# A fused mixture-of-experts stage: stationary weights in the up-projections

**Profile.** How to read it: one execution, slowest core, us unless ns; L and a number is a source line. 1 busy time by engine, 2 the same in 40 slices (tenths; PEclk the granted TensorE clock), 3 DMA queues, 4 the chain that set the end, 5 groups by cost and what they waited for, 6 DMA issues and landing times.

```text
span 3233.3 us, 43945 instructions
## 1 busy us (share of the span) xinstructions
PE 2959.5 (92%) x11164; PEld 1851.9 (57%) x11164; DVE 2757.9 (85%) x2074; ACT 2302.6 (71%) x5804; POOL 2762.6 (85%) x1184
## 2 busy tenths in 40 slices
PE   5899999999999999999999999999999997389998
PEld 4555555565566556555555555555555554256665
DVE  1999999999999999999999999999999999733232
ACT  4778878777777777787777787777787776434443
POOL 3999999999999999999999999999999998433433
PEclk7999999999999999999999999999999999689999
DMA  5333333333333333333333333333333322312221
GB/s 163 115 126 132 132 131 121 124 122 131 130 130 109 123 123 121 127 131 131 129 130 125 131 131 128 123 124 118 128 131 132 124 106 103 76 50 62 61 62 49
DMA packets 72410, 375.30 MB, mean 116 GB/s; under 512 B 17739, under 2 KB 42885, under 8 KB 55493
## 3 DMA queue, kind: packets, MB, share of 16 engines
q1 hardware_dynamic: 63748, 351.30, 31.2%
q0 software_dynamic: 8512, 22.46, 2.4%
HBM read 343.01 MB, written 30.71 MB: 116 GB/s over the span
## 4 chain that ended last, share of the span: by engine, by line
PE 37%; DVE 33%; issue 14%; ACT 12%; POOL 2%; DVEq 1%; DMA 0%; ACTq 0%; SPq 0%; POOLq 0%
DVE da_ps L1115 21%; PE y_ps L958 10%; PE misc L899 7%; ACT da_ps L776 6%; DVE dbu_s L1115 6%; PE up_ps L1039 4%; DVE hc L1126 4%; PE y_ps L953 4%; PE dn_ps L1064 3%; PE up_ps L1045 3%; POOL dbu_s L546 1%; PE misc L911 1%; PE misc L928 1%; PE y_ps L970 1%; PE at_ps L1055 1%
## 5 line engine op out<-in xcount | busy, mean ns | idle before, releaser
L546 POOL TENSOR_TENSOR dbu_s<-rows_bc,du 128x1644 f32<-128x1644 f32 x512 | 1727.1, 3387 | 35.0 <-POOL hp L558 26.7
L776 ACT ACTIVATE da_ps<-delta,a_neg 128x274 f32<-128x274 f32 x3072 | 1340.9, 479 | 401.0 <-DVE hc L1126 316.1
L1115 DVE TENSOR_TENSOR_SCAN da_ps<-da_ps,dbu_s 128x825 f32<-128x825 f32 x704 | 1313.7, 1866 | 61.2 <-ACT da_ps L776 61.1
L958 PE MATMUL y_ps<-hc,ident 128*128 128x512 f32 (+1 forms) x2816 | 1163.4, 544 | 66.1 <-DVE hc L1126 66.0
L958 PEld LDWEIGHTS y_ps<-hc,ident 128*128 128x128 f32 x2816 | 534.1, 199 | 561.5 <-issue 415.5
L1126 DVE TENSOR_TENSOR hc<-da_ps,rows_bc 128x822 f32<-128x822 f32 x704 | 714.7, 1015 | 75.0 <-PE y_ps L958 2.8
L1115 DVE TENSOR_TENSOR_SCAN dbu_s<-da_ps,dbu_s 128x825 f32<-128x825 f32 x320 | 597.2, 1866 | 12.8 <-ACT da_ps L776 12.8
L558 POOL TENSOR_TENSOR hp<-dbu_s,rows_bc 128x822 f32<-128x822 f32 x320 | 569.8, 1781 | 35.8 <-DVE dbu_s L1115 35.7
L953 PE MATMUL y_ps<-hp,ident 128*128 128x512 f32 (+1 forms) x1280 | 504.6, 516 | 0.0
L953 PEld LDWEIGHTS y_ps<-hp,ident 128*128 128x128 f32 x1280 | 249.8, 195 | 209.6 <-issue 166.3
L899 PE MATMUL misc<-hx,inT 96*128 96x274 f32 x1152 | 281.6, 399 | 2.1 <-DVE diag_d L1095 1.5
(11 more groups left out here) (154 smaller groups left out, 3047.4 us busy)
## 6 DMA issues: line engine op xcount, KB each, us to landing
rows_bc<-bc_rows SPq DMA_DIRECT2D x128, 2192.0 KB, 8.9
xt<-in_patches SPq DMA_DIRECT2D x32, 591.0 KB, 3.8
h<-h_s SPq DMA_DIRECT2D x32, 222.8 KB
xh<-h SPq DMA_DIRECT2D x32, 222.8 KB
rows<-xh SPq DMA_DIRECT2D x32, 148.5 KB
rows<-xh SPq DMA_DIRECT2D x32, 147.0 KB
rows_bc<-in_w_head SPq DMA_DIRECT2D x1, 4096.0 KB, 12.1
rows<-xh SPq DMA_DIRECT2D x32, 115.5 KB
```

The source lines that it names most:

```text
L546: gp.tensor_tensor(dbu_s[:, s:s + 2, :, 1:LP], b_all[k][:, n:n + 2, :].unsqueeze(2).to_broadcast([128, 2, J, L]), du[:, k, :, :].unsqueeze ...
L776: e = act.activation(da_ps[:, u % 2, LP * j + 1:LP * j + LP], delta[:, k, j, :], ACT.Exp, scale=a_neg[:, J * k + j, n:n + 1])
L958: mm = pe.matmul(y_ps[:, a:b], ident[:, :], hc[:, (dve_units(0, u) + 2 * ND * p) % RING, a:b], start=False, stop=last)
L1115: dve.tensor_tensor_scan(o, a, b, 0.0, ALU.mult, ALU.add).then_inc(scan_ok, 1)
```

**Old kernel.**

- time, median of 3 runs: 3237.0 us (3236.95 to 3238.73)
- profiled execution: its time, its span: 3235.09 us, 3233.3 us
- granted TensorE clock, mean: 0.944
- busy over the span: PE 92%, POOL 85%, DVE 85%, ACT 71%, PEld 57%
- stage of the experts: first up-projection at 2848.2 us, last at 3214.2 us

**Reference program.**

```python
h = tok(x)                                   # patches -> tokens, 32 x 197 x 192
h = concatenate([h, txt], axis=1)            # 32 x 274 x 192
h = h + attn(layernorm(h))                   # selective scan in two directions
h = h + ffn(layernorm(h))

# ffn: top-1 routing over 8 experts, DIM = 192, HID = 512, all float32
route = softmax(hidden @ router_w + router_b)
max_prob, max_ind = max(route), argmax(route)
for e in range(8):
    oe = silu(x @ w1[e]) * (x @ w2[e]) @ w3[e]      # tokens of expert e
out = out.astype(bfloat16) * max_prob
```

**Modification.** The two operands of the up-projections change places. The expert's weights become the stationary operand, in pieces of 128 hidden channels, and the transposed tokens (128 columns) move. The result in PSUM then has the hidden channels on the partitions and the tokens in the columns, which is the layout in which the down-projection takes it as its stationary operand. The transposes of the activations, their copy by ScalarE and their PSUM bank go away, and the down-projection of t-1 follows in the same turn as the up-projection of t. ScalarE copies the expert's head weights (128 x 1024) beside the rest weights (128 x 512), two tiles ahead; TensorE waits for both before the up-projection.

```diff
+        head = [sb(s3, f"head{p}", [128, 2, HID]) for p in range(2)]
         rest = [sb(s3, f"rest{p}", [128, HID]) for p in range(2)]
...
-        actT = [sb(s3, f"actT{p}", [128, HC, 128]) for p in range(2)]
...
-        at_ps = ps(ps3, "at_ps", [128, 512])
...
-            def rest_copy(t):
+            def weights_copy(t):
 
                 e = act.value_load(texp_i[0:1, t:t + 1], min_val=0, max_val=E - 1)
                 if t >= 2:
                     act.wait_ge(up_ok, t - 1)
+                act.activation(head[t % 2][:, :, :], wh_s[:, :, bass.ds(e, 1), :].rearrange("p a o h -> p a (o h)"), ACT.Copy)
                 act.activation(rest[t % 2][:, :], wr_s[:, bass.ds(e, 1), :].rearrange("p o h -> p (o h)"), ACT.Copy)\
-                   .then_inc(rest_ok, 1)
+                   .then_inc(weights_ok, 1)
...
-            for t in range(NX + 1):
+            for t in range(NX):
...
                     xsT_copy(t + 2)
-                    rest_copy(t + 2)
-                if t >= 1:
-                    act.wait_ge(actT_ps, t)
-                    if t >= 3:
-                        act.wait_ge(dn_ok, t - 2)
-                    act.activation(actT[(t - 1) % 2][:, :, :], at_ps[:, :].rearrange("p (a b) -> p a b", a=HC), ACT.Copy)\
-                       .then_inc(actT_ok, 1)
+                    weights_copy(t + 2)
...
-            for t in range(NX + 2):
+            for t in range(NX + 1):
                 if t < NX:
-                    e = expert_of(t)
                     pe.wait_ge(xsT_ok, t + 1)
+                    pe.wait_ge(weights_ok, t + 1)
                     if t >= 2:
                         pe.wait_ge(act_ok, t - 1)
                     for n in range(2):
-                        pe.matmul(up_ps[:, t % 2, n, :], xsT[t % 2][:, n, :],
-                                  wh_s[:, n, bass.ds(e, 1), :].rearrange("p o h -> p (o h)"), start=True, stop=False)
-                    pe.wait_ge(rest_ok, t + 1)
-                    for c in range(2):
+                        for c in range(HC):
+                            q = slice(128 * c, 128 * c + 128)
+                            pe.matmul(up_ps[:, t % 2, n, q], head[t % 2][:, n, q], xsT[t % 2][:, n, :],
+                                      start=(c == 0), stop=False)
+                    for c in range(HC):
                         for n in range(2):
-                            r, q = slice(DR - DR * n, 2 * DR - DR * n), slice(HID // 2 * c, HID // 2 * c + HID // 2)
-                            mm = pe.matmul(up_ps[:, t % 2, n, q], xsT[t % 2][r, 1 - n, :],
-                                           rest[t % 2][r, q], start=False, stop=(c == 1))
+                            r, q = slice(DR - DR * n, 2 * DR - DR * n), slice(128 * c, 128 * c + 128)
+                            mm = pe.matmul(up_ps[:, t % 2, n, q], rest[t % 2][r, q], xsT[t % 2][r, 1 - n, :],
+                                           start=False, stop=(c == HC - 1))
                     mm.then_inc(up_ok, 1)
                 if t + 2 < NX:
                     transpose_x(t + 2)
-                if 1 <= t <= NX:
+                if t >= 1:
+                    e = expert_of(t - 1)
                     pe.wait_ge(act_ok, t)
                     if t >= 2:
-                        pe.wait_ge(actT_ok, t - 1)
+                        pe.wait_ge(ys_ok, t - 1)
                     for c in range(HC):
-                        mm = pe.transpose(at_ps[:, 128 * c:128 * c + 128], act_s[(t - 1) % 2][:, 128 * c:128 * c + 128],
-                                          ident[:, :])
-                    mm.then_inc(actT_ps, 1)
-                if t >= 2:
-                    e = expert_of(t - 2)
-                    pe.wait_ge(actT_ok, t - 1)
-                    if t >= 3:
-                        pe.wait_ge(ys_ok, t - 2)
-                    for c in range(HC):
-                        mm = pe.matmul(dn_ps[:, 0:D], actT[t % 2][:, c, :],
+                        mm = pe.matmul(dn_ps[:, 0:D], act_s[(t - 1) % 2][:, 128 * c:128 * c + 128],
                                        w3_s[:, c, bass.ds(e, 1), :].rearrange("p o h -> p (o h)"),
                                        start=(c == 0), stop=(c == HC - 1))
                     mm.then_inc(dn_ok, 1)
...
                     if t >= 2:
-                        dve.wait_ge(actT_ps, t - 1)
+                        dve.wait_ge(dn_ok, t - 1)
                     dve.tensor_tensor(act_s[t % 2][:, :], g1[t % 2][:, :], up_ps[:, t % 2, 1, :], ALU.mult).then_inc(act_ok, 1)
-                if t >= 2:
-                    v = t - 2
+                if t >= 1:
+                    v = t - 1
```

More of the change, by code:

```diff
@@ L251, in early_fusion_kernel @@
         g1_ok = sem("g1_ok")
-        rest_ok = sem("rest_ok")
+        weights_ok = sem("weights_ok")
         act_ok = sem("act_ok")
-        actT_ps = sem("actT_ps")
-        actT_ok = sem("actT_ok")
         dn_ok = sem("dn_ok")
@@ L842, in rest_copy @@
                     act.wait_ge(up_ok, t - 1)
+                act.activation(head[t % 2][:, :, :], wh_s[:, :, bass.ds(e, 1), :].rearrange("p a o h -> p a (o h)"), ACT.Copy)
                 act.activation(rest[t % 2][:, :], wr_s[:, bass.ds(e, 1), :].rearrange("p o h -> p (o h)"), ACT.Copy)\
-                   .then_inc(rest_ok, 1)
+                   .then_inc(weights_ok, 1)
             act.wait_ge(w3_in, 16 * W3_DMAS)
             act.wait_ge(idx_ok, 4)
-            rest_copy(0)
-            rest_copy(1)
+            weights_copy(0)
+            weights_copy(1)
             xsT_copy(0)
             xsT_copy(1)
-            for t in range(NX + 1):
+            for t in range(NX):
                 if t < NX:
```

**Outcome.** New time over old: 0.9903, so faster.

The changed kernel takes 3204.57 us (median of 4 executions, 3200.66 to 3207.8), against 3236.97 us for the kernel before (4 executions, 3230.79 to 3238.73). The ratio is 0.9903, with a 95% interval of 0.9886 to 0.992: the kernel is 26 to 37 us faster.

A forecast was written before the change was run, and what follows sets the result against it. It took TensorE to set the pace: a tile of 1.74 + 1.08 + 0.28 + 1.31 = 4.41 us, 0.48 less, times 76 is 36 us; with 4 us taken off the gain, 3205 us, 3195 to 3229 in 8 cases of 10.

The forecast's parts named there:

- the gain of a tile: Expert stage, TensorE: a tile takes 4.41 us, 0.48 less; times 76 that is 36 us.
- 4 us taken off beforehand: Whole gain: reduced by 4 us because weight loads as long as the matmuls (0.11 us each) may not hide fully.
- TensorE sets the pace: Expert stage: head projections start 4.89 us apart with no gap before any matmul; the other engines have slack.
- The 64-row part stays parallel: 64-row up-projections: row halves still work in parallel, so 16 pieces take 8 x 0.11 plus 0.2 overhead, 1.08 us.
- The rival: 64-row up-projections: loads no longer overlap, 16 take 1.74 us, a tile 5.07, the kernel 3251 us; slower had chance 0.09.
- The head copy stays off the path: ScalarE: new head copy takes 1.06 us, 2.7 us of work in all, under 4.4; weights copied about two tiles ahead.
- The head: Head projections on TensorE: 16 pieces of 128 columns, each with its own load, take 1.74 us against 1.81.
- The edges: Stage ends: tail loses some 2 us; longer copies at the start and wider wait before up-projections give about as much back.

**Why the prediction was right.**

The forecast was 3205 us, faster; measured 3204.57. The direction, the bound and the mechanism held. The agreement to half a microsecond is luck: the gain of a tile was put 0.14 us too high, 11 us over the stage, and three things made up for it, 4 us taken off beforehand for another reason, 4 us gained at the two ends of the stage where nothing was forecast, and 3.5 us from outside the stage.

**The main cause.** The kernel is faster because TensorE, which sets the pace of the expert stage before and after, no longer transposes the activations: 0.43 us of 4.89 in each of 76 tiles. With the four transposes alone put back into the changed kernel, unread by anybody, it took 3237.1 us, the time of the kernel before (ratio 1.0007, 0.9997 to 1.0016). With the old up-projections and no transposes (another computation of the same size) it took 3200.07 us against 3235.01. A tile grew by 0.43 us with the transposes back and was 0.44 shorter than before without them; the exchange of the operands costs 0.10, so that 0.34 is left.

**TensorE sets the pace.** Held: no gap before its matmuls near 3005 us in either kernel, and tiles of 4.89 and 4.55 us that are the sum of its parts.

**The 64-row part stays parallel: 1.08 us forecast.** Held: 1.09. The 0.2 us of overhead that the forecast took over from the old part is there too: the second pair of records starts 0.21 us after the first instead of 0.11, and the transposes behind start 0.20 us after the last pair. The rival, that the 64-row loads no longer overlap and the kernel goes to 3251 us, names a real danger, and the order of the loops decides it. With the loops exchanged, so that the four matmuls of one half of the rows come ahead of the four of the other, the part took 1.64 us, and the kernel 3249.82. That is near the rival's 3251, but not for its reason: by the distances between the records the halves still overlap, and the second starts 0.55 us late. The order in the changed kernel alternates halves, as the old one did. The Trainium skill, page "TensorEngine Tiling (Array Packing)", section "Tiling Modes", says that different tiles of the array can load and multiply in parallel; the trace of the changed kernel agrees, with two 64-row loads that start together at 3003.31 us.

**The head copy stays off the path.** Held: with the copy made twice the kernel took 3202.86 us at an unchanged tile of 4.55 us. ScalarE's silu, xsT copy and two weight copies are 2.7 us of work in a tile; with a second head copy 3.7 us, which still fits. With one head copy, the weights of a tile are ready 3.4 us before its up-projection starts.

**The head: 1.74 us forecast, 1.88 measured.** This term was mis-sized, and with it the gain of a tile (0.48 forecast, 0.34 measured). The pieces' own rate was nearly right, 0.11 us each. But the 1.81 us of the old head are the distance to the start of the 64-row part, so they include the crossing to it, while 16 times the distance between transposes includes none. Without the 64-row matmuls the new head fills 1.78 us instead of 1.88, and the old one 1.72 instead of 1.81: the crossing costs 0.09 to 0.10 in both forms. I compared a price with the crossing to one without it, and that is 0.10 of the 0.14 us; the other 0.04 is that a piece takes 0.111 us and not 0.109. Over 76 tiles 0.14 us is 11 us, 8 of them the crossing. The 4 us that the forecast took off were meant for loads that hide badly; at 0.002 us a piece, 3 us at most can be put down to them. The same page and section of the Trainium skill state that a change of the tiling mode drains TensorE; that fits the crossing, though the runs show only its cost and not its mechanism.

**The edges.** Forecast: 2 us gained at the tail, as much given back at the start, and 4 us taken off for loads that hide badly. Measured in the profiled executions: the tail after the last head projection is 3.5 us shorter, the first two tiles are 0.6 us shorter, and 73 tiles give 24.8 us. The stage as a whole is 28.9 us shorter, against 32 forecast. The gain at the start goes with TensorE's granted clock, which rose sooner there: the up-projections of the first tile took 1.6 us less. In the kernel with two head copies, where the clock rose late as in the kernel before, the first two tiles took 10.0 us, against 9.4 before and 8.8 in the changed kernel.

**The rest.** The medians differ by 32.4 us, 3.5 more than the stage gives. The stage starts at 2842.6 us in the profiled execution of the changed kernel and at 2848.2 in that of the kernel before, after identical work; in the profiled executions of four variants with that same work ahead of the stage it starts between 2843.1 and 2849.2. This spread covers the difference, and 28.9 us lies inside the interval of the ratio (26 to 37 us). I take the change to be worth about 29 us; the runs do not settle it more closely.

**What to carry to other kernels.**

Where a product is transposed only to become the stationary operand of the next, let the weights be stationary in the first product: its result then comes out in the layout that the second wants. Here the same number of columns moved, in pieces of 128 instead of 512, at 0.10 us more a tile, and 0.43 us of transposes went away. This pays where TensorE sets the pace, as it did here. Let matmuls of half the rows alternate between the halves, each half with a PSUM bank of its own as here (1.09 us, or 1.64 us when one half comes ahead of the other), and when pricing a group by distances between starts, ask whether the distance includes the crossing to another shape of matmul.

**What the hardware showed unexpectedly.**

Going from matmuls of 128 rows to matmuls of 64 costs TensorE 0.09 to 0.10 us each time, whether the matmuls ahead move 128 or 512 columns (1.88 against 1.78 us, 1.81 against 1.72 us without the 64-row matmuls). The way back costs as much: from the last 64-row record to the first transpose it is 0.20 us, where records of one kind start 0.11 apart.

By the starts of their records, TensorE began matmuls on the second half of the rows ahead of matmuls on the first half that come before them in the program. With the four matmuls of one half placed ahead of the four of the other, the second series of eight records started 0.55 us after the first, with three records of the first still to start. That the two series are the two halves is inferred from their distances, not named in the trace.

The granted clock came back at different times in the same place. TensorE had been idle ahead of the first transposes of the tokens and then worked at a granted clock of 0.50, which is 1.2 GHz. In the kernel before the transposes started at 2846.00 us and the clock rose in the microsecond from 2853:

```profile
2852.00:2853.00 1.00, 1.00 (x6) 0.83 (x8) 0.00 (x0) 0.00 (x0) 0.00 (x0) 0.50 0.00 0
2853.00:2854.00 1.00, 1.00 (x9) 0.52 (x6) 0.00 (x0) 0.17 (x1) 0.00 (x0) 0.76 0.00 0
2854.00:2855.00 1.00, 1.00 (x5) 0.52 (x4) 0.54 (x1) 0.87 (x3) 0.00 (x0) 1.00 0.00 0
```

In the changed kernel they started at 2841.01 and the clock rose from 2844 (columns: window, us, busy time and instructions of PE, PEld, DVE, ACT, POOL, granted clock, DMA share, GB/s):

```profile
2843.00:2844.00 1.00, 1.00 (x7) 1.00 (x6) 0.00 (x0) 0.98 (x2) 0.75 (x1) 0.50 0.67 174
2844.00:2845.00 1.00, 1.00 (x8) 1.00 (x7) 0.00 (x0) 0.51 (x1) 0.94 (x1) 0.67 0.57 129
2845.00:2846.00 1.00, 1.00 (x13) 0.88 (x13) 0.00 (x0) 0.00 (x0) 0.00 (x1) 1.00 0.57 160
```

For this reason the first head projection took 3.7 us in one and 2.9 us in the other. With the head copy made twice, the same code of TensorE took 3.7 us again, and 2.8 and 3.6 us in the kernels with the transposes put back and with the row halves in turn. One profile of each does not tell whether the change has a part in it; at most 1.6 us of the result hangs on it (from the first head projection to the transposes behind the 64-row part it was 5.55 us before and 3.96 after).
